# Value sums of the cross attention issued together, and the last stage's gate weights split in two parts during the second feed-forward part

### What is the reference?

```python
# cross attention with its feed-forward part (tag a2): 16 heads of 32 channels
xn, yn = _ln(x, ...), _ln(ctx, ...)
q, k, v = xn @ wq, yn @ wk, yn @ wv                 # per head
o = softmax(q @ k.T * 32 ** -0.5) @ v               # 512 x 1601 weights per head
x_out = x + o @ li1_w + li1_b
x = x + x_out + gelu(_ln(x_out, ...) @ li2_w + li2_b) @ li3_w + li3_b
x = _layernorm(x)
# last stage: 256 -> 1024 -> 1024 -> 1024 -> 256
h = silu((x @ w1.T) * w1_s) * ((x @ w2.T) * w2_s)   # the gate
h = gelu((h @ h1.T) * h1_s)
h = gelu((h @ h2.T) * h2_s)
x = _layernorm(x + (h @ w3.T) * w3_s)
```

### What was edited?

In the jobs with `pairs` (the cross attention) both halves of the value sums of the block before are issued one behind the other, in a block's second part. In `mlp` the normalized rows and the residuals fetched back have one buffer where they had two. When `mlp` runs for the second time, it loads the two gate weights of the last stage into the places of its own raw weights and splits each into a high and a low part during its second batch. The last stage makes its gate products from these parts, three float32r matmuls for each float32 one, splits the turned input too (one buffer instead of two), and issues the loads of its hidden tiles before those of its other weights.

```diff
             for part in range(2):
                 sums = [("values", *blocks[at - 2 + part], 1 - part)] if at > 1 - part else []
-                if job.summed and part == 0:
+                if job.pairs:
+                    sums = [("values", *blocks[at - 1], i) for i in range(2)] if part and at else []
+                elif job.summed and part == 0:
                     yield from sums
...
         for block, part in ((-2, 1), (-1, 0), (-1, 1)):
-            yield "values", *blocks[block], part
+            if block == -1 or not jobs[0].pairs:
+                yield "values", *blocks[block], part
...
+            if cross:
+                self.gate_parts = [[self.sb(self.ctx, f"{n}_{part}", [P, KC, FF], F32R) for part in ("high", "low")] for n in ("w1", "w2")]
...
         def fetch(b):
-            if b >= 2:
-                sp.wait_ge(*has("residual_in", tag, b - 2))
+            if b:
+                sp.wait_ge(*has("residual_in", tag, b - 1))
...
+            elif part == "gates_split":
+                act.wait_ge(*has(("w1_landed", "w2_landed")[i]))
+                act.activation(self.gate_parts[i][0][:, :, :], gate_raw[i], ACT.Copy).then_inc(*up("weight_high", "gate", i))
...
+            if part == "gates_split":
+                hi, lo = self.gate_parts[i]
+                v.wait_ge(*has("weight_high", "gate", i))
+                v.tensor_tensor(lo[:, :, :], gate_raw[i], hi[:, :, :].bitcast(F32), ALU.subtract).then_inc(*up("weight_low", "gate", i))
...
+                if b:
+                    v.wait_ge(*self.full("mlp_x", b - 1, KC - 1))
...
+            elif part == "gates":
+                sp.wait_ge(*has("weight_low", f"{tag}_li{2 + i}_w"))
+                sp.dma_start(gate_raw[i], self.a[("w1_w", "w2_w")[i]]).then_inc(*self.lands(("w1_landed", "w2_landed")[i]))
...
+        if last:
+            parts[6] += [("gates", 0), ("gates", 1)]
+            parts[10] += [("gates_split", 0)]
+            parts[12] += [("gates_split", 1)]
         for b, *part in in_step(NB, parts, 8):
+            if part[0] in ("gates", "gates_split") and b != 1:
+                continue
...
-                    self.product(bank[:, :], [(w[:, k, fs], xt[:, k, :]) for k in range(KC)]).then_inc(*self.fills("sf_" + n, b, f))
+                    self.split_product(bank[:, :], [((w[0][:, k, fs], w[1][:, k, fs]), (xh[:, k, :], xl[:, k, :])) for k in range(KC)]
+                                       ).then_inc(*self.fills("sf_" + n, b, f))
...
+            if part == "turn":
+                for k in range(KC):
+                    v.wait_ge(*has("x_high", b, k))
+                    v.tensor_tensor(xl[:, k, :], self.bank("sf_x", b, k)[:, :], xh[:, k, :].bitcast(F32), ALU.subtract
+                                    ).then_inc(*self.frees("sf_x", b, k))
```

More of the change, by code:

```diff
@@ L1770, in mlp @@
         w3 = self.raw_weight(scope, f"{tag}_li3_w", [P, FC, C])
+        gate_raw = w2[0][:, :, :], w3[0][:, :, :].rearrange("p f c -> p (f c)").rearrange("p (k f) -> p k f", k=KC)
         bias = f"L1_xattn_{tag}_li3_b"
@@ L1773, in mlp @@
         sources = (0, 2) if last else (1,)
-        back = [[sb(f"back{n}_{i}", [P, TB, C]) for i in range(2)] for n in range(len(sources))]
-        Set = namedtuple("Set", "xh nh nl xb")
-        sets = [Set(sb(f"xh{i}", [P, TB, C]), sb(f"nh{i}", [P, KC, T], F32R), sb(f"nl{i}", [P, KC, T], F32R),
+        back = [sb(f"back{n}", [P, TB, C]) for n in range(len(sources))]
+        xh = sb("xh", [P, TB, C])
+        Set = namedtuple("Set", "nh nl xb")
+        sets = [Set(sb(f"nh{i}", [P, KC, T], F32R), sb(f"nl{i}", [P, KC, T], F32R),
                     sb(f"xb{i}", [P, TB, C])) for i in range(2)]
@@ L1782, in fetch @@
         def fetch(b):
-            if b >= 2:
-                sp.wait_ge(*has("residual_in", tag, b - 2))
+            if b:
+                sp.wait_ge(*has("residual_in", tag, b - 1))
             for n, source in enumerate(sources):
[L1786 to L1789, removed]
+                sp.dma_start(back[n][:, :, :], self.batch(self.parked[source], b)).then_inc(*self.lands("back_landed", b))
+        fetch(0)
         def pe_part(b, part, i=0):
@@ L1795, in pe_part @@
                 for k in range(KC):
-                    self.turn(psum, u.xh, k, "mlp_x", b)
+                    self.turn(psum, xh, k, "mlp_x", b)
             elif part == "f":
@@ L1846, in dve_part @@
             u, x = sets[b % 2], self.batch(self.X, b)
-            if part == "stats" and b:
+            if part == "gates_split":
+                hi, lo = self.gate_parts[i]
+                v.wait_ge(*has("weight_high", "gate", i))
+                v.tensor_tensor(lo[:, :, :], gate_raw[i], hi[:, :, :].bitcast(F32), ALU.subtract).then_inc(*up("weight_low", "gate", i))
+            elif part == "stats" and b:
                 self.moments(lambda t: x[:, t, :], TB, "in", tag, b)
             elif part == "norm":
-                self.normalize(lambda t: u.xh[:, t, :], lambda t: x[:, t, :], TB, "in", tag, b)
+                if b:
+                    v.wait_ge(*self.full("mlp_x", b - 1, KC - 1))
+                self.normalize(lambda t: xh[:, t, :], lambda t: x[:, t, :], TB, "in", tag, b)
             elif part == "turned":
@@ L1875, in pool_part @@
                     g.tensor_tensor(u.xb[:, t, :], x[:, t, :], row[bias], ALU.add).then_inc(*up("bias_added", b))
-                g.wait_ge(*has(f"back_landed{b % 2}", b))
+                g.wait_ge(*has("back_landed", b))
                 for n in range(len(sources)):
                     g.wait_ge(*has("bias_added", b))
-                    m = g.tensor_tensor(u.xb[:, :, :], u.xb[:, :, :], back[n][b % 2][:, :, :], ALU.add)
+                    m = g.tensor_tensor(u.xb[:, :, :], u.xb[:, :, :], back[n][:, :, :], ALU.add)
                     m.then_inc(*up("bias_added" if n + 1 < len(sources) else "residual_in", *(
@@ L1891, in sp_part @@
         def sp_part(b, part, i=0):
-            if part == "bias" and b + 2 < NB:
-                fetch(b + 2)
+            if part == "bias" and b + 1 < NB:
+                fetch(b + 1)
+            elif part == "gates":
+                sp.wait_ge(*has("weight_low", f"{tag}_li{2 + i}_w"))
+                sp.dma_start(gate_raw[i], self.a[("w1_w", "w2_w")[i]]).then_inc(*self.lands(("w1_landed", "w2_landed")[i]))
             elif part == "affine":
@@ L1916, in scaled_ffn @@
         sb = lambda n, s, d=F32: self.sb(scope, "sf_" + n, s, d)
[L1917 to L1921, removed]
+        w1, w2 = self.gate_parts
         psum = Ring(self.banks)
@@ L1927, in scaled_ffn @@
         whole, gates = [sb(f"t{i}", [P, T]) for i in range(3)], [sb(f"s{i}", [P, T]) for i in range(2)]
-        xts, rs = [sb(f"xt{i}", [P, KC, T]) for i in range(2)], [sb(f"r{i}", [P, TB, C]) for i in range(2)]
+        xh, xl = (sb(n, [P, KC, T], F32R) for n in ("xh", "xl"))
+        rs = [sb(f"r{i}", [P, TB, C]) for i in range(2)]
         tiles = [(b, n, f) for b in range(NB) for n in ("h1", "h2") for f in range(FC)]
@@ L1956, in scaled_ffn @@
             load(t)
[L1957 to L1960, removed]
+        w3 = self.weight(scope, "w3_landed", "w3_w", [P, FC, C])
+        row = self.rows(scope, ["w3_s"], "sf")
         def pe_part(b, part, f=0):
-            xt, fs = xts[b % 2], slice(P * f, P * f + P)
+            fs = slice(P * f, P * f + P)
             if part == "turn":
@@ L1968, in pe_part @@
                 for n, w in (("w1", w1), ("w2", w2)):
-                    if b == f == 0:
-                        pe.wait_ge(*has(f"{n}_landed"))
                     if f == 0:
@@ L1975, in pe_part @@
                     pe.wait_ge(*self.empty("sf_" + n, b, f))
-                    self.product(bank[:, :], [(w[:, k, fs], xt[:, k, :]) for k in range(KC)]).then_inc(*self.fills("sf_" + n, b, f))
+                    self.split_product(bank[:, :], [((w[0][:, k, fs], w[1][:, k, fs]), (xh[:, k, :], xl[:, k, :])) for k in range(KC)]
+                                       ).then_inc(*self.fills("sf_" + n, b, f))
             elif part in ("h1", "h2"):
                 t = tiles.index((b, part, f))
-                (wh, wl), (xh, xl) = splits[t % 3], first if part == "h1" else second
+                (wh, wl), (sh, sl) = splits[t % 3], first if part == "h1" else second
                 if f == 0:
@@ L1984, in pe_part @@
                 pe.wait_ge(*has("weight_low", t))
-                self.split_product(bank[:, :], [((wh[:, k, :], wl[:, k, :]), (xh[:, k, :], xl[:, k, :])) for k in range(FC)]
+                self.split_product(bank[:, :], [((wh[:, k, :], wl[:, k, :]), (sh[:, k, :], sl[:, k, :])) for k in range(FC)]
                                    ).then_inc(*self.fills("sf_h", b, part, f))
@@ L1998, in act_part @@
             if part == "turn":
-                if b >= 2:
-                    act.wait_ge(*self.full("sf_w2", b - 2, FC - 1))
+                if b:
+                    act.wait_ge(*self.full("sf_w2", b - 1, FC - 1))
                 for k in range(KC):
```

(13 more changed lines are left out.)

### Where does the old version spend its time?

One profiled execution on the slowest core, in us unless ns is written; L12 is line 12 of the kernel. 1 busy time (PEld: TensorE's weight loads), 2 busy tenths in 40 slices (PEclk: granted clock), 3 DMA queues, 4 the chain that ended last, 5 costly groups with the idle time before them and its releaser, 6 DMA issues. The chain is left out here.

```text
span 4300.9 us, 58733 instructions
## 1 busy us (share of the span) xinstructions
PE 3672.1 (85%) x22060; PEld 2143.0 (50%) x22060; DVE 2263.7 (53%) x4083; ACT 1655.6 (38%) x3025; POOL 969.1 (23%) x1022
## 2 busy tenths in 40 slices
PE   6679999999997974688877488999999996799998
PEld 4433444444433752345546344555555544576767
DVE  6647667566672345444435356666676534434332
ACT  1125546546464211233334124545545454222222
POOL 1100000000001011233233314554545453200000
PEclk9857989979997986789988769999999998899999
DMA  1111211212110401434421152433434311121211
GB/s 35 33 44 44 61 36 45 52 40 63 35 47 22 151 6 48 66 59 62 64 44 50 47 70 44 63 57 55 66 51 64 56 24 63 55 74 54 64 59 59
DMA packets 144194, 229.41 MB, mean 53 GB/s; under 512 B 40868, under 2 KB 90792, under 8 KB 140840
## 3 DMA queue, kind: packets, MB, share of 16 engines
q1 hardware_dynamic: 143912, 225.65, 25.2%
HBM read 99.39 MB, written 8.91 MB: 25 GB/s over the span
## 5 line engine op out<-in xcount | busy, mean ns | idle before, releaser
L897 DVE TENSOR_REDUCE a_mp<-bank 128x1 f32<-128x384 f32 (+2 forms) x1280 | 704.4, 591 | 485.7 <-PE bank L755 478.1
L863 ACT ACTIVATE a_p<-bank 128x512 f32<-128x512 f32 (+1 forms) x1088 | 594.3, 596 | 686.1 <-PE bank L780 667.9
L863 ACT ACTIVATE mx_p<-bank 128x512 f32<-128x512 f32 (+3 forms) x1088 | 548.9, 557 | 500.0 <-PE bank L780 279.2
L897 DVE TENSOR_REDUCE mx_mp<-bank 128x2 f32<-128x768 f32 (+4 forms) x640 | 597.8, 956 | 271.2 <-PE bank L755 163.9
L933 POOL TENSOR_TENSOR a_pair<-a_p 128x512 f32<-128x512 f32 x384 | 489.0, 1304 | 513.3 <-ACT a_p L863 513.3
L755 PE MATMUL bank<-a_ks,a_qs 96*128 96x384 f32 (+2 forms) x1280 | 449.3, 422 | 77.4 <-issue 56.2
L780 PE MATMUL bank<-a_qs,a_ks 98*128 98x512 f32 (+1 forms) x1088 | 427.7, 460 | 40.0 <-DMA a_qs<-a_mt 24.9
L755 PEld LDWEIGHTS bank<-a_ks,a_qs 96*128 96x128 f32 x1280 | 258.0, 203 | 234.1 <-issue 137.4
L201 POOL TENSOR_TENSOR rs<-ve,neghalf 128x4 f32<-128x4 f32 (+2 forms) x80 | 77.4, 968 | 1304.9 <-DVE ve L196 1261.5
L780 PE MATMUL bank<-mx_qs,mx_ks 50*128 50x512 f32 (+3 forms) x1088 | 351.9, 505 | 20.6 <-DMA mx_qs<-mx_mt 13.0
L755 PE MATMUL bank<-mx_ks,mx_qs 48*128 48x384 f32 (+4 forms) x1280 | 324.7, 448 | 11.8 <-issue 7.4
(11 more groups left out here) (293 smaller groups left out, 5557.0 us busy)
## 6 DMA issues: line engine op xcount, KB each, us to landing
sf_raw<-in_h_w SPq DMA_DIRECT2D x64, 512.0 KB, 3.5
a_ks<-a_kh SPq DMA_DIRECT2D x96, 192.0 KB, 4.5
ex_w<-in_L_ffn_w SPq DMA_DIRECT2D x16, 1024.0 KB, 5.0
a_qs<-a_qh SPq DMA_DIRECT2D x64, 256.0 KB, 5.9
mx_ks<-mx_kh SPq DMA_DIRECT2D x192, 48.0 KB, 2.1
a_ks<-a_kl SPq DMA_DIRECT2D x48, 192.0 KB, 5.2
mx_qs<-mx_qh SPq DMA_DIRECT2D x128, 64.0 KB, 2.2
mx_rec<-mx_flat SPq DMA_DIRECT2D x128, 64.0 KB, 2.0
```

The costliest lines, as they stand in the source:

```text
L863: act.activation(probs[place % len(probs)][0:kp, q0:T], self.bank(part, n, kb, h)[0:kp, q0:T], ACT.Exp, scale=scale).then_inc(*self.frees( ...
L897: v.tensor_reduce(best[:, tiled * j:tiled * j + tiled, i, ci], bank[:, 0:w] if tiled == 1 else bank[:, :, 0:w], AX.X, ALU.max).then_inc(*s ...
```

### What were the times without the change?

| stretch of the trace | us | TensorE busy | VectorE | ScalarE | GpSimd | granted clock |
|---|---|---|---|---|---|---|
| cross attention, main part, 2560 to 3528 | 968 | 922.0 | 613.9 | 493.3 | 493.4 | 0.97 |
| its end and the start of the feed-forward part, 3528 to 3600 | 72 | 45.3 | 8.7 | 26.7 | 28.8 | 0.84 |
| second feed-forward part, 3600 to 3736 | 136 | 106.6 | 70.3 | 50.2 | 44.0 | 0.89 |
| last stage, 3736 to 4301 | 565 | 527.6 | 197.5 | 141.1 | 4.0 | 0.97 |

### Faster or slower?

The edit saved 1.6% of the run time.

The changed kernel took 4238.46 us in the median (4230.66 to 4428.77 in 4 runs), the kernel before 4297.54 us beside it: a ratio of 0.9844, with a 95% interval from 0.982 to 0.9868.

A forecast was written before the change was run, and what follows sets the result against it. It took TensorE to bound all three places where the change acts. 4295.5 - 23.5 (gate products) - 12 (start) - 20 (cross attention) + 2 (splits) gave about 4242 us, range 4220 to 4278 us.

The forecast's parts named there:

- Cross attention: Cross attention: joining the halves of value sums saves 25 us, less 5 us for maxima, so 20 us.
- 115 joins at 0.22 us: Cross attention: about 115 of 208 blocks have halves apart; joining saves 0.22 us each, 25 us.
- 5 us for bunched maxima: Cross attention: maxima more bunched against three banks, 0.55 to 0.62 us each on VectorE, take 5 us off the saving.
- The rival that the maxima would cost 62 us: Cross attention: TensorE waits 0.3 us more in 208 blocks, 62 us; kernel near 4299 us; chance of slower 0.04.
- Gate products: Last stage: a gate phase goes from 27.63 to about 21.75 us; four batches save 23.5 us.
- Start of the last stage: Last stage: start waits 14.35 us behind the weights; with them in place about 2 us remains, saving 12 us.
- Splits in the feed-forward part: Second feed-forward part: two splits, 1.91 us on ScalarE and 2.29 us on VectorE, mostly hidden by eight banks; 2 us charged.

### Why was the prediction right, and which terms were not?

The forecast was 4242 us and the measured median 4238.5 us, against 4297.5 us for the kernel before. The main cause is that TensorE, which bounds the cross attention, changes less often between full tiles and tiles of 32 columns: with the new order of the value sums alone the kernel took 43 us less than before, and the cross attention went from 1169.8 to 1131.9 us. The rest is the last stage, 570.4 to 535.7 and 537.3 us, less about 7 us that the feed-forward part lost. That the total came so near was partly luck: the terms add up to 53.5 us and the three stages gave 68 to 70 us, but the stages ahead of them ran longer, and the medians differ by 59 us.

**Cross attention: right mechanism, size too small by half.** The forecast was 115 joins at 0.22 us, less 5 us for maxima tiles that come more bunched: 20 us. Measured were 41 to 44 us. The count was right: over the stage the groups of 32-column work fell from 335 to 216, by 119. The price was not. It had 0.14 us for the end of a group and 0.08 us for its beginning, and left out the full tile behind the group. By the starts in the timeline the end of a group before a full tile takes 0.13 us more, a full tile in front of a group 0.09 us more and a full tile behind a group 0.10 us more (a score tile takes 0.34 us there, 0.24 us behind another full tile). That is 0.32 us, and a stretch of 104 blocks became 0.33 us shorter for each of the 64 groups that went there. With one tile put back between the halves, and both still as early as in the change, the cross attention was again 1169.8 us long; that tile alone took 0.37 us, where in a run of full tiles the same tile takes about 0.18 us. The Trainium skill, TensorEngine Tiling (Array Packing), section Key Properties, says that a change of tiling mode, unlike a change of tile, drains TensorE. The traces agree: a half in the middle of a row holds TensorE about 0.44 us, one before a full tile 0.57 us.

The 5 us for bunched maxima were wrong as well. Over the same 104 blocks TensorE's waits for them rose from 6.7 to 9.5 us, but its waits for VectorE's turned maxima fell from 6.1 to 3.6 us. The rival that the maxima would cost 62 us did not come.

A row is not always worth this; its place counts. With the row put where the second half had stood, the cross attention took 1173.4 us. Over 104 blocks that order lost 22.9 us against the changed kernel: about 7 us by 21 more groups, since the weight sums now stand apart, 4.7 us by longer waits, and by an estimate 8 us by a granted clock of 0.967 in place of 0.983.

**Gate products: right.** The forecast for a gate phase was 96 x 0.2265, or 21.75 us, in place of 27.63 us; the phases took 21.80 to 21.82 us, the first, at a granted clock of 0.89, 24.57 us. The four phases together went from 111.9 to 90.0 us, 21.9 us where 23.5 us were forecast. By the stage the split products were worth 19.3 us: with the early loads and plain products the last stage took 555.0 us, with the split products too 535.7 us. The input's low part puts 0.7 us into the start, and phases of the hidden layers take 43.8 us at a granted clock of 1.00 and 45.4 us at a mean of 0.96, which moves a stage by 1 or 2 us from profile to profile.

**Start of the last stage: right in size, for another reason.** The forecast was 12 us, because the start waits 14.35 us behind weights that would now be in place. The first gate product came 12.9 us sooner. But in the kernel before it did not wait for the gate weights: these landed 4.8 and 7.3 us behind the stage's first load, and the product started 16.5 us behind it. The chain there shows what it waited for:

```profile
3733.15 11.56 DMA sf_raw<-in_h_w
3744.73 1.06 ACT sf_wh L1944
3745.79 0.98 ACT sf_xt L2003 x2
3747.01 29.47 PE bank L222 x64
```

ScalarE had the splits of two hidden tiles (`sf_wh`) in front of the copy of the input (`sf_xt`), and these tiles (`sf_raw`) were loaded behind the gate weights. The change took the gate weights out of that queue, and it also put the splits behind the copy, an edit that the shortened diff leaves out. The kernel with early loads and plain products, which has both, took 15.4 us less in this stage than the kernel before. No run has one of the two alone, so how they share the 12.9 us is open; by the landing times at least 9.2 of the 16.5 us were no wait for the gate weights.

**Splits in the feed-forward part: too cheap.** The forecast was 2 us, because the part counted as bound by TensorE and a queue of eight banks would hide most of 8.4 us. But TensorE did not bind it everywhere, it was busy 106.6 of 136 us there before the change, and the part became 7 us longer. The timeline of the changed kernel shows how:

```profile
3600.99 5.20 POOL L1894 TENSOR_TENSOR ma_xb<-ma_xb,ma_back 128x1024 f32<-128x1024 f32 x2
...
3604.19 4.15 DVE L1859 TENSOR_TENSOR w_low<-raw_a_li_w,w_high 128x2048 fp32r<-128x2048 f32 x1 [0.24 <-ACT w_high L1848]
3608.26 1.37 DVE L208 TENSOR_SCALAR ma_xh<-X,mv,rs 128x256 f32<-128x256 f32 x4
...
3609.69 1.97 PE L217 MATMUL bank<-ident,ma_xh 128*128 128x128 f32 x8 [4.38 <-DVE ma_xh L208]
...
3617.35 2.29 DVE L1859 TENSOR_TENSOR w_low<-raw_a_li_w,w_high 128x2048 fp32r<-128x2048 f32 x1 [1.11 <-ACT w_high L1848]
3619.56 0.69 DVE L1852 TENSOR_TENSOR ma_nl<-ma_t,ma_nh 128x512 fp32r<-128x512 f32 x1
...
3620.30 0.79 PE L229 MATMUL bank<-ma_nh,wh_a_li_w 128*128 128x512 f32 x1 [4.22 <-DVE ma_nl L1852]
```

The banks do not help, because what TensorE waits for is not a bank but the next batch's rows. In VectorE's order of work the first subtraction stands in front of the normalized rows (`ma_xh`), the second in front of the low part of the same batch (`ma_nl`). The waits of the whole part, in the changed kernel:

```profile
PE bank L217 <- DVE ma_xh L208: 16.9, 4, 6.1
PE bank L229 <- DVE ma_nl L1852: 9.5, 3, 4.2
```

In the kernel before:

```profile
PE bank L217 <- DVE ma_xh L208: 14.6, 4, 6.1
PE bank L229 <- DVE ma_nl L1843: 7.0, 3, 3.5
```

These are 4.8 us more. The rest goes with the clock, whose mean over the part fell from 0.87 to 0.85. Behind the two waits the changed kernel shows it (columns as in the busy times above):

```profile
3591.00:3606.00 15.00, 14.31 (x98) 12.94 (x96) 7.84 (x16) 6.26 (x9) 9.20 (x7) 1.00 0.05 22
3606.00:3621.00 15.00, 7.09 (x22) 5.70 (x23) 11.46 (x23) 7.62 (x11) 1.21 (x2) 0.69 0.21 70
3621.00:3636.00 15.00, 15.00 (x89) 13.48 (x88) 6.35 (x18) 5.07 (x8) 2.06 (x3) 0.86 0.00 1
```

TensorE was busy 7.09 us of 15 and its mean granted clock was 0.69, and the next 15 us, in which it was busy throughout, began at the lower level too (0.86). With the splits cut into eight pieces at places where TensorE has longer steps, the part took 142.9 us, and 140.8 us in a second kernel with these pieces: as in the kernel before. With the loads and single buffers but no splits it took 141.8 us, so the splits are the cause.

**The total.** The last three stages lost 68 to 70 us, the medians differ by 59 us, and by 60 and 65 us in two later measurements. The stages ahead took 2418.5 us in the one profile of the kernel before, at a granted clock of 0.851, and 2438.4 and 2423.1 us in those of the changed one, at 0.838 and 0.845. What sets that clock was not settled; another kernel with both parts of the change took 2411.0 us there, at 0.854.

### What carries over to other kernels?

Where TensorE bounds a stage, count how often its timeline changes between full tiles and 32-column tiles, and price a change from all sides: the end of the group (0.13 us here), the full tile in front of it (0.09 us) and the one behind it (0.10 us). Joining groups pays only where the parts were not filling a wait: the same joining in an attention that waits for ScalarE's exponentials cost 95 us. Before a wait is put down to a load, look at what stands in front of the last step on its own engine, and when that load landed. Work put on an engine with time to spare must be placed by what stands behind it in that engine's order, in pieces short enough for the gaps there.

### What was not expected of the hardware?

The same subtraction of 128x2048 float32 elements on VectorE took 4.15 us while GpSimd added tiles (3600.99 to 3606.19 us in the timeline above), and 2.29 us while GpSimd was idle. The overlap is 2.0 us and the excess 1.86 us, so VectorE made almost no progress while GpSimd worked. The Trainium skill, SBUF — State Buffer, section SBUF: two separate sides, says that the two engines share a pair of ports, which one of them holds for a whole instruction while the other waits, also for a VectorE operation with two inputs in that memory. This pair of rows agrees.

A row of two halves costs the same as one piece of 512 columns: 1.00 us before a full tile in both, and the cross attention took 1129.9 us with one piece, 1126.2 and 1129.1 us with two.
